# Twelve-head graph attention on one core: a group in three chunk steps of four graphs in place of six pair steps of two

## The diff under test

A step now handles one chunk of heads in all four graphs: three steps a group, and each score bank is filled whole (four graphs of one head). The bank for the transposes is gone; those of graph b go into score bank b, after all score blocks of the step have been read. The bank set free is a third one for projections. A step of TensorE is: values of chunk s-2, scores of chunk s, two or three projections, a wait for the logits of the step, eight transposes, a projection, eight transposes, a projection. ScalarE copies the four transposed units between the second and the third exponential unit. The layer norm of a group is finished one group later than before, and the second group stands outside the loop, which then runs over 13 groups.

```diff
-    STEPS = UNITS // 2
+    STEPS = NC
     SCALE = float(HID) ** -0.5
-    A_RING, E_RING, PT_RING = 4, 6, 4
+    A_RING, E_RING, PT_RING = 4, 12, 4
...
         ps_scores = [psum(f"ps_scores{h}", [P, 512]) for h in range(HC)]
-        ps_probsT = psum("ps_probsT", [P, HC * N])
         ps_oT = psum("ps_oT", [P, 512])
-        ps_proj = [psum(f"ps_proj{i}", [P, 512]) for i in range(2)]
+        ps_proj = [psum(f"ps_proj{i}", [P, 512]) for i in range(3)]
+        QK_BANK = (0, 1, 0, 1, 2, 0)
+        V_BANK = (1, 2, 0, 1)
+        OUT_BANK = (2, 0, 1, 2)
...
+            body(-1, prev2=False, prev=False, cur=False, nxt=True)
+            body(0, prev2=False, prev=False, cur=True, nxt=True)
+            body(1, prev2=False, prev=True, cur=True, nxt=True)
+            with engine.Fori(2, GROUPS - 1) as g:
+                body(g, prev2=True, prev=True, cur=True, nxt=True)
+            body(GROUPS - 1, prev2=True, prev=True, cur=True, nxt=False)
+            body(GROUPS, prev2=True, prev=True, cur=False, nxt=False)
```

More of the change, by code:

```diff
@@ L137, in pair_of, with known @@
             return (g, s) if cur else None
+        def known(g, value):
+            return isinstance(g, int) and g == value
         def bodies(engine, body):
[L140 to L155, removed]
+            body(-1, prev2=False, prev=False, cur=False, nxt=True)
[5 more added lines that the diff above has]
+            body(GROUPS, prev2=True, prev=True, cur=False, nxt=False)
         block = ctx.enter_context(nc.Block())
@@ L194, in body @@
                     load_adj(g + 1)
+                if prev2:
+                    store(g - 2)
                 if cur:
@@ L237, in scale @@
                                         ALU.mult).then_inc(probs_scaled, 1)
-            def body(g, prev, cur, nxt):
+            def body(g, prev2, prev, cur, nxt):
                 for s in range(STEPS):
+                    if prev and s == 0:
+                        for b in range(GB):
+                            add_bo(g - 1, b)
                     if nxt and cur and s == 2:
@@ L245, in body @@
                                                     ALU.subtract).then_inc(xT_lo_done, 1)
[L246 to L259, removed]
+                    for j in range(GB):
+                        if cur:
+                            scale(g, GB * s + j)
+                        if nxt and cur and s == 2 and j == 1:
+                            pool.wait_ge(adj_loaded, (g + 2) * 16)
+                            pool.wait_ge(logits_done, at(g, UNITS, UNITS - 1))
+                            for b in range(GB):
+                                negate_adj(g + 1, b)
+                        if prev and cur and s == 2 and j == 3:
+                            pool.wait_ge(var_eps_done, at(g - 1, 1, 0))
+                            nc.gpsimd.tensor_tensor(inv_std[:], var_eps[:], neg_half[:], ALU.pow).then_inc(inv_std_done, 1)
                 if prev and not cur:
@@ L286, in copy_qk @@
                 act.wait_ge(qk_product, at(g, 2 * NC, i))
-                if not (isinstance(g, int) and g == 0):
-                    act.wait_ge(scores_done, at(g - 1, STEPS, 2 * c + 1))
-                nc.scalar.copy((q_sb if is_q else k_sb)[:, c], qk_bank(g, i)[:]).then_inc(qk_copied, 1)
+                if not known(g, 0):
+                    act.wait_ge(scores_done, at(g - 1, STEPS, c))
+                nc.scalar.copy((q_sb if is_q else k_sb)[:, c], ps_proj[QK_BANK[i]][:]).then_inc(qk_copied, 1)
             def copy_probs_T(g, u, first):
                 act.wait_ge(transposed, at(g, UNITS, u))
[L294 to L305, removed]
+                if not first and u % GB == 0:
[8 more added lines that the diff above has]
+            def body(g, prev2, prev, cur, nxt):
                 if not cur and nxt:
@@ L398, in v_copy, with round_xT @@
                     dve.wait_ge(rows_loaded, 32)
[L399 to L404, removed]
+                if b == 0 and prev:
+                    dve.wait_ge(values_done, at(g - 1, STEPS, STEPS - 1))
+                nc.vector.tensor_tensor(v[:, b], ps_proj[V_BANK[b]][:, 0:HID], bv_rows[:], ALU.add).then_inc(v_done, 1)
+            def round_xT(g, kc):
                 if kc == 0:
                     dve.wait_ge(xT_loaded, g * 16)
-                    dve.wait_ge(*((v_product, at(g - 1, GB, GB - 1)) if prev else (qk_product, at(g - 1, 2 * NC, 2 * NC - 1))))
+                    dve.wait_ge(v_product, at(g - 1, GB, GB - 1))
                 nc.vector.tensor_copy(xT_hi[:, kc], xT_raw[:, kc]).then_inc(xT_hi_done, 1)
@@ L413, in residual @@
                 dve.wait_ge(bo_added, at(g, GB, b))
-                if b == 0 and not (isinstance(g, int) and g == 0):
+                if b == 0 and not known(g, 0):
                     dve.wait_ge(stored, g * 16)
@@ L435, in last_layer_norms @@
             def last_layer_norms(g):
-                banks = ps_proj + ps_scores[2:4]
+                banks = ps_proj + ps_scores[0:1]
                 for b0 in (0, 2):
@@ L454, in body @@
                 for s in range(STEPS):
[L455 to L458, removed]
                     if cur:
                         logits_waits(g, s)
-                    if w := pair_of(g, s - 2, prev, cur):
+                    w = chunk_of(g, s - 2, prev, cur)
+                    if w and s < 2:
                         low_oT(*w)
-                    if nxt and cur and s == 2:
-                        round_xT(g + 1, 0, prev)
+                    if prev and cur and s == 2:
+                        residual(g - 1, 0, ps_proj[OUT_BANK[0]])
@@ L465, in body @@
                     if cur:
[L466 to L473, removed]
+                        for j in range(GB):
+                            minus_logits(g, GB * s + j)
+                    if cur and s == 1:
@@ new lines, in body @@
+                    if cur:
+                        absolute_max(g, GB * s + 1)
+                        scale_of_rows(g, GB * s + 1)
+                    if w and s == 2:
+                        low_oT(*w)
+                    if prev and cur and s == 2:
+                        for b in range(GB):
+                            statistics(g - 1, b)
+                    if prev2 and s == 0:
+                        dve.wait_ge(inv_std_done, at(g - 2, 1, 0))
+                        for b in range(GB):
+                            normalise(g - 2, b)
@@ L494, in body @@
+                    if cur:
+                        absolute_max(g, GB * s + 2)
+                        scale_of_rows(g, GB * s + 2)
+                        absolute_max(g, GB * s + 3)
+                    if prev and cur and s == 2:
                         for b in range(GB):
                             mean_and_variance(g - 1, b)
-                    if prev and cur and s in (4, 5):
-                        if s == 4:
-                            dve.wait_ge(inv_std_done, at(g - 1, 1, 0))
-                        for b in (2 * (s - 4), 2 * (s - 4) + 1):
-                            normalise(g - 1, b)
+                        var_plus_eps(g - 1, 0, GB, var_eps_done)
@@ L501, in body @@
+                    if cur and s == 1:
+                        v_copy(g, 3, prev)
+                    if nxt and cur and s == 1:
+                        for kc in range(NC):
+                            round_xT(g + 1, kc)
                     if cur:
-                        absolute_max(g, 2 * s + 1)
-                        if prev and s == 3:
-                            var_plus_eps(g - 1, 0, GB, var_eps_done)
-                        scale_of_rows(g, 2 * s + 1)
+                        scale_of_rows(g, GB * s + 3)
@@ L528, in project_qk @@
                             pe.wait_ge(xT_hi_done, kc + 1)
-                        last = pe.matmul(qk_bank(g, i)[:], parts[n][0][:, kc, cols], parts[n][1][:, kc],
+                        last = pe.matmul(ps_proj[QK_BANK[i]][:], parts[n][0][:, kc, cols], parts[n][1][:, kc],
                                          start=(n == 0 and kc == 0), stop=(n == 2 and kc == NC - 1))
-                if 2 in passes:
-                    last.then_inc(qk_product, 1)
+                last.then_inc(qk_product, 1)
             def project_v(g, b):
@@ L538, in project_v @@
                     for kc in range(NC):
-                        last = pe.matmul(ps_proj[b % 2][:, 0:HID], x_part[:, kc, nodes], w_part[:, kc],
+                        last = pe.matmul(ps_proj[V_BANK[b]][:, 0:HID], x_part[:, kc, nodes], w_part[:, kc],
                                          start=(n == 0 and kc == 0), stop=(n == 2 and kc == NC - 1))
@@ L553, in project_out @@
                     last.then_inc(out_product, 1)
-            def scores(g, s, prev):
-                c = s // 2
-                if s % 2 == 0:
-                    pe.wait_ge(qk_copied, at(g, 2 * NC, 2 * c + 1))
-                if s or prev:
-                    pe.wait_ge(logits_done, at(g, UNITS, 2 * s - 1))
-                for j in range(2):
```

(93 more changed lines are left out.)

140 lines of the change are left out of this document (14 added, 126 removed).

## What the kernel has to compute

```python
def _L0_gnn_ref(x, encoding_bias, Wq, Wk, Wv, bv, Wo, bo):   # x (64,128,384), encoding_bias = adj (64,128,128)
    q = (x @ Wq.T).reshape(B, N, NUM_HEADS, HEAD)
    k = (x @ Wk.T).reshape(B, N, NUM_HEADS, HEAD)
    v = (x @ Wv.T + bv).reshape(B, N, NUM_HEADS, HEAD)
    a = jnp.einsum('bnhd,bmhd->bhnm', q, k) * SCALE + encoding_bias[:, None, :, :]
    pad_mask = jnp.all(a == 0, axis=-1)
    a = jnp.where(pad_mask[..., None], -jnp.inf, a)
    a = jnp.nan_to_num(jax.nn.softmax(a, axis=-1))
    o = jnp.einsum('bhnm,bmhd->bnhd', a, v).reshape(B, N, HIDDEN)
    return o @ Wo.T + bo

out = _layernorm(x + _L0_gnn_ref(x, adj, Wq, Wk, Wv, bv, Wo, bo))   # eps 1e-5, no gain
```

## The kernel as it stood

| what | value |
|---|---|
| median of three runs | 678.83 us |
| the profiled execution's own time | 680.0 us |
| its span in the trace | 678.2 us |
| granted TensorE clock, mean over the span | 0.989 |
| TensorE matmuls busy | 636.6 us (94%) |
| VectorE busy | 569.0 us (84%) |
| ScalarE busy | 487.9 us (72%) |
| GpSimd busy | 371.6 us (55%) |
| chain that ended last | TensorE 74%, VectorE 14%, ScalarE 5%, issue 5% |

### Its profile

One profiled execution on the slowest core, in us unless ns is written; L12 is line 12 of the kernel. 1 busy time (PEld: TensorE's weight loads), 2 busy tenths in 40 slices (PEclk: granted clock), 3 DMA queues, 4 the chain that ended last, 5 costly groups with the idle time before them and its releaser, 6 DMA issues.

```text
span 678.2 us, 19793 instructions
## 1 busy us (share of the span) xinstructions
PE 636.6 (94%) x5856; PEld 523.4 (77%) x5856; DVE 569.0 (84%) x2603; ACT 487.9 (72%) x1922; POOL 371.6 (55%) x390
## 2 busy tenths in 40 slices
PE   5989999999999999999999999999999999999954
PEld 3858879687887978778787887978788797878843
DVE  5576888888888888889889898988988888888893
ACT  2578686776868677687777868678685867768770
POOL 2255474645657365574736647464565736556361
PEclk9989999999999999999999999999999999999987
DMA  8110103131201313111131310213130131311012
GB/s 276 58 48 17 34 19 105 46 108 46 91 22 42 108 46 108 46 52 56 46 108 46 108 45 19 90 46 108 46 102 13 40 108 46 108 46 48 6 52 85
DMA packets 29859, 44.93 MB, mean 66 GB/s; under 512 B 1168, under 2 KB 27536, under 8 KB 29840
## 3 DMA queue, kind: packets, MB, share of 16 engines
q1 hardware_dynamic: 29840, 44.70, 20.4%
HBM read 32.11 MB, written 12.58 MB: 66 GB/s over the span
## 4 chain that ended last, share of the span: by engine, by line
PE 74%; DVE 14%; ACT 5%; issue 5%; DMA 1%; POOL 0%; DVEq 0%; POOLq 0%; ACTq 0%
PE ps_proj L529 24%; PE ps_proj L539 15%; PE ps_probsT L575 10%; PE ps_scores L566 9%; PE ps_oT L589 8%; PE ps_proj L550 8%; DVE neg_logits L369 5%; DVE xT_hi L409 4%; ACT probs L280 3%; ACT k_sb L290 1%; DVE y L416 1%; DVE oT_lo L392 1%; DMA w_raw<-in_wvT 1%; DMA w_raw<-in_wkT 1%; DVE neg_max L369 1%
## 5 line engine op out<-in xcount | busy, mean ns | idle before, releaser
L236 POOL TENSOR_TENSOR probs<-probs,row_scale 128x512 f32<-128x512 f32 x192 | 204.8, 1067 | 262.8 <-DVE row_scale L387 261.1
L280 ACT ACTIVATE probs<-neg_logits,neg_max 128x128 f32<-128x128 f32 x768 | 299.4, 393 | 38.3 <-DVE neg_max L369 38.3
L369 DVE CUSTOM_DVE_ANT_0 neg_logits<-ps_scores,neg_adj 128x128 f32<-128x128 f32 x768 | 169.8, 285 | 0.3 <-PE ps_scores L566 0.3
L297 ACT COPY probs_T<-ps_probsT 128x512 f32<-128x512 f32 x192 | 110.5, 575 | 66.7 <-PE ps_probsT L575 66.4
L280 ACT ACTIVATION_READ_ACCUMULATOR probs<-neg_logits,neg_max 128x1 f32 x768 | 145.4, 189 | 0.0
L377 DVE TENSOR_REDUCE abs_max<-neg_logits 128x4 f32<-128x512 f32 x192 | 130.0, 677 | 0.0
L575 PE MATMUL ps_probsT<-ident,probs 128*128 128x128 f32 x768 | 121.2, 280 | 4.5 <-POOL probs L236 3.7
L575 PEld LDWEIGHTS ps_probsT<-ident,probs 128*128 128x128 f32 x768 | 88.1, 141 | 24.9 <-POOL probs L236 4.4
L392 DVE TENSOR_TENSOR oT_lo<-ps_oT,oT_hi 128x256 fp32r<-128x256 f32 x96 | 40.8, 425 | 54.7 <-PE ps_scores L566 33.6
L303 ACT CAST oT_hi<-ps_oT 128x256 fp32r<-128x256 f32 x96 | 35.5, 370 | 64.4 <-PE ps_oT L589 64.4
L566 PE MATMUL ps_scores<-k_sb,q_sb 32*128 32x128 f32 x1536 | 70.3, 297 | 0.7 <-ACT q_sb L290 0.7
(11 more groups left out here) (59 smaller groups left out, 1073.3 us busy)
## 6 DMA issues: line engine op xcount, KB each, us to landing
x_rows<-in_x SPq DMA_DIRECT2D x16, 768.0 KB, 4.5
xT_raw<-in_xT SPq DMA_DIRECT2D x15, 768.0 KB, 5.5
out<-y SPq DMA_DIRECT2D x15, 768.0 KB, 4.0
adj_raw<-in_adj SPq DMA_DIRECT2D x16, 256.0 KB, 5.6
xT_raw<-in_xT SPq DMA_DIRECT2D x3, 256.0 KB, 4.3
out<-y SPq DMA_DIRECT2D x2, 384.0 KB, 2.5
w_raw<-in_wkT SPq DMA_DIRECT2D x1, 576.0 KB, 4.0
w_raw<-in_wqT SPq DMA_DIRECT2D x1, 576.0 KB, 6.1
```

The costliest lines, as they stand in the source:

```text
L236: nc.gpsimd.tensor_tensor(e, e, row_scale[:, u % E_RING].unsqueeze(2).to_broadcast([P, HC, N]), ALU.mult).then_inc(probs_scaled, 1)
L280: last = nc.scalar.activation(probs[:, r, h], neg_logits[:, u % A_RING, h], ACT.Exp, scale=-1.0, bias=neg_max[:, r, h:h + 1], accum_out=ex ...
L297: nc.scalar.copy(probs_T[:, u % PT_RING].rearrange("p h n -> p (h n)"), ps_probsT[:]).then_inc(probs_T_done, 1)
L369: last = nc.vector.tensor_tensor_reduce(out=neg_logits[:, u % A_RING, h], in0=ps_scores[h][:, j * N:(j + 1) * N], in1=neg_adj[:, u % GB], ...
```

## Timing with the edit

New time over old: 1.0827, so slower.

The changed kernel takes 735.06 us (median of four runs, 733.48 to 737.54) against 679.06 us of the kernel before, measured beside it: 1.0827 times as long, 95% interval 1.0795 to 1.086. It is slower by 56 us, far above the range of the prediction.

The account below looks back on a forecast made before the run. TensorE was taken to bound the steady loop, its period falling to about 39.5 us. From 678.8 us, less 17 over 14 periods, less 4 in the fill, plus 8 in the drain: about 666 us, 8 times in 10 between 655 and 680.

Parts of the forecast that it names:

- TensorE's own work: TensorE in the steady loop: fewer changes of block and no wait for the residual sum, leaving 37.5 to 38 us a group.
- 15 block changes: TensorE's blocks per group go from 36 to 21; about 0.15 us for each that goes, 2.2 us a group.
- The wait for the logits: Transposes in the score banks wait until VectorE has read all sixteen score blocks; TensorE waits about 2 us, third step.
- The base of the sum: One group of four graphs in the steady loop before the change, taken as 40.74 us.
- The ends: Outside the loop: the fill gains about 4 us, the drain, with one group more to normalise, costs 8 us.
- The strongest way to the other side: ScalarE's copies and VectorE's late rows chain across steps: period 41.2 us, time about 687 us; slower given 0.15.

## Looking back

### Why the prediction was wrong

**The main cause.** In the change two blocks of TensorE need a copy which another engine's program places too late. The values of the third step of a group need all four copies of v, and VectorE makes the fourth behind a row scale that waits for the third exponential unit, ScalarE's exponentials of one graph and four heads (a wait of 2.28 us on TensorE). The first scores of a group need the copy of q, and ScalarE makes it behind the fourth exponential unit (1.73 us). With both copies put earlier, and nothing else altered, the kernel took 674.97 us in place of 735.06 us, and 679.06 us is the kernel before: these two places are the whole slowdown. The trace of the kernel before shows neither wait in its loop: in one group there the copy of q was done 11.7 us ahead of its scores, and the last copy of v for a block of values 2.9 and 6.4 us ahead of the two blocks.

**The step that failed.** The prediction held that after the change TensorE waits once for VectorE's logits (the transposes may start only when VectorE has read all scores of the step), about 2 us a group, and for nothing else, and so put the period at 39.5 us. It followed the logits and not the other operands of the next block. It had even noted that the last exponentials come late on ScalarE, but not what is queued behind them. In its place the runs showed two waits a group for copies, 2.28 us for v and 1.73 us for q, with a lower clock behind many of them, while the logits cost TensorE 8.3 us in the whole run. The measured period is 44.12 us; with the two copies put earlier it is 40.08 us.

**What it did not price at all.** Behind these waits the granted clock often fell: in one group it was 1.00 before the wait for v and 0.50 in a stretch of 2.05 us behind it. Filling the waits with products that nobody reads held the clock at 0.990 over the span and took the time from 735.06 to 710.90 us, with the waits still there: 24.2 us of the slowdown are the clock's. It takes both waits to cost that much. In 14 periods the clock fell behind 18 of the 28 waits; with the copy of v alone put earlier (687.88 us) it fell behind 3 of the 14 that were left, with the copy of q alone put earlier (707.99 us) behind 5 of 14. So each of these edits gave back most of the clock's part, and their gains, 47.2 and 27.1 us, add up to more than the 60.1 us of both. The Trainium skill, page "TensorE: Matmul & The Clock Gate", section "What's actually happening", says that the clock has two levels, 1.2 and 2.4 GHz, and that how busy the engine has lately been decides between them. The traces agree, with 1.00 granted up to the wait and 0.50 behind it.

**TensorE's own work was nearly right.** The prediction put it at 37.5 to 38 us a group after the change. With both copies early and the clock at 1.00 it is 37.98 us, against 39.28 us before. That it lies in the range is in part luck. The sum was 40.74 us less 2.2 and 0.71 us, its base was 0.56 us too long (below), and the saving of 1.3 us is smaller than the 2.2 us that 15 block changes at 0.15 us were to give: a joined block of scores takes 1.10 us against two of 0.65, one of values 1.01 against two of 0.58, but eight transposes in one block take 0.79 us, and two blocks of four took 0.42 and 0.36. Joining the transposes gave nothing.

**The wait for the logits was right in size and wrong in place.** With both copies early it is 0.98, 0.33 and 0.67 us in the three steps, 2.0 us in all. The prediction had about 2 us, all of it in the third step, from a VectorE 3 us late. With the change as it is, VectorE is early there and waits 1.96 us for the scores.

**The base of the sum was too long.** The prediction took 40.74 us for a group before, from a stretch that takes in the same wait in two neighbouring groups. From first scores to first scores over 14 periods it is 40.18 us. So even its own 39.5 us would have gained 0.7 us a period and not 1.2, some 10 us and not 17. With both copies early a period is 40.08 us (53.74 to 614.92 us): the three-step form itself gains 0.1 us a group, since the 1.3 us of TensorE's work and some 0.9 us of old waits are given back as 2.1 us of new ones. What makes that version 4 us faster than the kernel before is a fill shorter by 6.6 us against a longer drain (59.0 us from the first scores of the last group to the end, 55.3 before).

**The ends were about right.** They were to cost 4 us together (a gain of 4 in the fill, ahead of the loop, and a loss of 8 in the drain behind it); they cost 2.2 us (a gain of 2.6, a loss of 4.8 from the first scores of the last group on). From the last scores to the end, as the prediction counted, the drain went from 24.7 to 32.8 us, 8.1 us more. The strongest way to the other side that was named, ScalarE's copies and VectorE's late rows in a chain from step to step with 687 us, had the direction and the engines; it named no copy that a block waits for, and left out the clock.

### What to carry to other kernels

When steps are made longer, list for each block of the bottleneck engine every operand that another engine copies for it, and look at what stands ahead of that copy in that engine's program; a copy behind an operation that waits for a third engine is late by that wait. An idle gap of about 2 us on TensorE costs more than its length if the granted clock falls behind it, and products that nobody reads, put into the gap, tell the two costs apart. Where two edits gain less together than the sum of what each gains alone, look for a cost that either of them takes away; here it was the clock. Take the period of a loop from the same instruction in many turns, not from one stretch.

### What the runs showed of the hardware beyond that

VectorE's rounding of x, a cast of 128x512 that the change leaves as it is, took a median of 885 ns before and 418 ns after (45 of each). Before, it ran beside GpSimd's work; three rows of the kernel before:

```profile
317.24 1.29 POOL L244 TENSOR_TENSOR xT_lo<-xT_raw,xT_hi 128x512 fp32r<-128x512 f32 x1 [0.36 <-DVE xT_hi L409]
317.92 0.89 DVE L409 CAST xT_hi<-xT_raw 128x512 fp32r<-128x512 f32 x1
318.89 1.29 POOL L244 TENSOR_TENSOR xT_lo<-xT_raw,xT_hi 128x512 fp32r<-128x512 f32 x1 [0.36 <-DVE xT_hi L409]
```

The cast starts while a subtraction of GpSimd runs, and ends 0.28 us after it. In the loop before (75 to 601 us) that holds for all 42 casts: each starts under an operation of GpSimd and ends 0.28 to 0.30 us after that operation, whether the cast then lasts 0.59 or 0.89 us. After the change the three casts follow each other in 1.09 us, while GpSimd mostly waits. With both copies early the first of the three starts under GpSimd's scaling of the probabilities: it takes 0.86 us, ends 0.28 us after the scaling, and the three take 1.53 us. It is part of why VectorE's busy time fell from 35.11 us in a period to 32.44 us. The Trainium skill, page "SBUF — State Buffer", section "Who interferes with whom", says that VectorE and GpSimd share a pair of ports and that casts of VectorE can contend for it, under conditions that it gives. The rows agree with that: they show that the cast's end follows the end of GpSimd's operation. That the ports are the reason is argued and not shown, as no run here moved the cast alone.
